# Queueing the norm and the cos/sin preparation in more parts, with the two engines' parts in different places

## What was changed

The norm's `app`, which issued the normalization on VectorE and the high bf16 copy on ScalarE in one part, is split into `app` and `high`. The high copy of half 0 is issued in the part of the second `app`, that of half 1 with the first `low`, so that the number of parts stays seven. A cos/sin chunk becomes seven parts instead of four: two empty places after the load instead of one, then the sum (VectorE), the Sin (ScalarE), the high copy (ScalarE) and the low part (VectorE) each in a part of its own. Both chunks of a group are put into the list at the end of s = 2; before, one at the end of s = 3 and one at the end of s = 4. Where the parts are called directly one after the other, as in the FFN, the order of instructions on each engine is the old one.

```diff
             def app(i):
-                t = ln_apply(halves[i], halves[i], LN_X, i, st["t"])
-                tok["xn", i] = (t,)
-                if split:
-                    hi = xnh[:, i * 1024:(i + 1) * 1024]
-                    ac.wait(t, tok.get("xt_done"))
-                    tok["xn", i] = (ac.inc(lambda e: e.activation(hi, halves[i], AF.Copy)),)
+                tok["xn", i] = (ln_apply(halves[i], halves[i], LN_X, i, st["t"]),)
+
+            def high(i):
+                hi = xnh[:, i * 1024:(i + 1) * 1024]
+                ac.wait(*tok["xn", i], tok.get("xt_done"))
+                tok["xn", i] = (ac.inc(lambda e: e.activation(hi, halves[i], AF.Copy)),)
...
-            return parts + [lambda: low(0), lambda: low(1)] if split else parts
+            if not split:
+                return parts
+            return parts[:4] + [lambda: (app(1), high(0)), lambda: (high(1), low(0)), lambda: low(1)]
...
-            return [lambda: trig_load(which, kc, a, b), lambda: None,
-                    lambda: trig_sum(which, a, b), lambda: trig_pair(which, kc, b)]
+            return [lambda: trig_load(which, kc, a, b), lambda: None, lambda: None,
+                    lambda: trig_sum(which, a, b), lambda: trig_sin(which, a, b),
+                    lambda: trig_high(b), lambda: trig_low(which, kc, b)]
...
         def trig_sum(which, a, b):
             dv.wait(tok["trig_in"])
             if which == 0:
-                ta = dv.inc(lambda e: e.scalar_tensor_tensor(a, a, HALF_PI_REST, b, op0=ALU.add, op1=ALU.add))
+                t = dv.inc(lambda e: e.scalar_tensor_tensor(a, a, HALF_PI_REST, b, op0=ALU.add, op1=ALU.add))
             else:
-                ta = dv.inc(lambda e: e.tensor_add(a, a, b))
-            ac.wait(ta, t_const)
+                t = dv.inc(lambda e: e.tensor_add(a, a, b))
+            tok["trig_sum"] = t
+
+        def trig_sin(which, a, b):
+            ac.wait(tok["trig_sum"], t_const)
             if which == 0:
-                tsn = ac.inc(lambda e: e.activation(b, a, AF.Sin, bias=cst[:, 0:1], scale=1.0))
+                t = ac.inc(lambda e: e.activation(b, a, AF.Sin, bias=cst[:, 0:1], scale=1.0))
             else:
-                tsn = ac.inc(lambda e: e.activation(b, a, AF.Sin))
-            tok["trig_sin"] = tsn
-
-        def trig_pair(which, kc, b):
+                t = ac.inc(lambda e: e.activation(b, a, AF.Sin))
+            tok["trig_sin"] = t
+
+        def trig_high(b):
             ac.wait(tok["trig_sin"], tok.get("o_free"), tok.get("trig_st"))
-            th = ac.inc(lambda e: e.activation(obf[:, 0:1024], b, AF.Copy))
+            tok["trig_hi"] = ac.inc(lambda e: e.activation(obf[:, 0:1024], b, AF.Copy))
+
+        def trig_low(which, kc, b):
+            th = tok["trig_hi"]
             dv.wait(th)
...
-                if s in (3, 4) and g > 0:
-                    t0 = (g - 1) * tpp + (s - 3) * (tpp // 2)
-                    for i in range(t0, t0 + tpp // 2):
-                        if i < 2 * KC:
-                            later += trig_chunk(i)
+                if s == 2 and g > 0:
+                    for i in range((g - 1) * tpp, min(g * tpp, 2 * KC)):
+                        later += trig_chunk(i)
```

## The program it belongs to

```python
x = L0_attn_x                                        # (16, 2048, 1024) f32
# sliding-window attention: 16 heads of 64, blocks of 256 rows, keys of the block and the one before
x = x + _layernorm(attn(_layernorm(x), wq, wk, wv, wo))
# FFN
h = _layernorm(x)
real = jnp.einsum('bti,io->bto', h, jnp.cos(theta + theta_noise))
imag = jnp.einsum('bti,io->bto', h, jnp.sin(phi + phi_noise))
x = x + _layernorm(jnp.sqrt(real * real + imag * imag))
```

## Where the time went without the edit

| what | value |
|---|---|
| time, median of three | 2736.85 us |
| profiled execution: its own time | 2736.3 us |
| profiled execution: span of the slowest core | 2734.7 us (cores 2724.3 to 2734.7) |
| TensorE busy (matmul) | 2610.6 us, 95% |
| VectorE busy | 1253.0 us, 46% |
| ScalarE busy | 885.6 us, 32% |
| GpSimd busy | 515.8 us, 19% |
| granted TensorE clock, mean over the span, by core | 0.983 to 0.988 |

### One profiled run, no edit

The page is one execution under the profiler, slowest core; times in us unless marked ns, Lnnn a source line. Parts: engine busy times, 40 slices in busy tenths (PEclk is TensorE's granted clock), DMA queues, the critical chain, the costliest instruction groups (busy, mean ns, idle before and its releaser), DMA issues.

```text
span 2734.7 us, 46503 instructions; the slowest of 8 cores (2724.3 to 2734.7 us)
## 1 busy us (share of the span) xinstructions
PE 2610.6 (95%) x16923; PEld 1576.1 (58%) x17088; DVE 1253.0 (46%) x2564; ACT 885.6 (32%) x2061; POOL 515.8 (19%) x676
## 2 busy tenths in 40 slices
PE   7899999999999998989999999999999999999998
PEld 6556575757465656656575757566644444444443
DVE  5445444445454444344444444444454443443442
ACT  4324342424242424233232323232333222221221
POOL 0112131222122122212121212212122110111111
PEclk9999999999999999999999999999999999999999
DMA  7111212212121221212101010202322433423332
GB/s 249 63 29 57 55 55 57 62 53 70 39 70 40 70 59 51 63 48 61 32 32 32 32 39 25 63 1 63 124 62 93 116 85 108 116 80 113 107 83 58
DMA packets 173777, 185.68 MB, mean 68 GB/s; under 512 B 131824, under 2 KB 132080, under 8 KB 173040
## 3 DMA queue, kind: packets, MB, share of 16 engines
q1 hardware_dynamic: 173552, 182.69, 22.9%
HBM read 109.25 MB, written 41.94 MB: 55 GB/s over the span
## 4 chain that ended last, share of the span: by engine, by line
PE 86%; DVE 5%; issue 4%; ACT 3%; DMA 2%; SPq 0%; DVEq 0%; ACTq 0%; POOL 0%; POOLq 0%
PE pb L653 24%; PE pb L287 18%; PE pb L328 13%; PE pb L362 12%; PE pb L427 7%; PE pb L504 5%; PE pb L468 5%; PE pb L562 2%; DVE stats L444 1%; DVE pb L442 1%; DMA r_sb<-thb 1%; DVE x_sb L190 1%; ACT p_sb L447 1%; DMA r_sb<-phb 1%; SPq L59 0%
## 5 line engine op out<-in xcount | busy, mean ns | idle before, releaser
L287 PE MATMUL pb<-xth,wreg 128*128 128x256 bf16 x3840 | 704.4, 276 | 27.5 <-ACT k_sb L306 27.5
L456 POOL TENSOR_SCALAR p_sb<-p_sb,stats 128x384 f32<-128x384 f32 (+2 forms) x512 | 339.1, 674 | 1382.9 <-DVE stats L452 776.5
L447 ACT ACTIVATE p_sb<-pb,stats 128x384 f32<-128x384 f32 (+2 forms) x512 | 286.2, 560 | 785.5 <-DVE stats L444 743.3
L287 PE MATMUL pb<-xtl,wreg 128*128 128x256 bf16 x1920 | 527.8, 275 | 0.0
L287 PEld LDWEIGHTS pb<-xth,wreg 128*128 128x128 bf16 x3840 | 378.2, 98 | 141.2 <-issue 94.3
L442 DVE TENSOR_TENSOR pb<-pb,mask_s 128x256 f32<-128x256 f32 (+1 forms) x512 | 209.9, 410 | 365.7 <-PE pb L427 365.5
L328 PE MATMUL pb<-wreg,xth 128*128 128x512 bf16 x979 | 309.5, 395 | 47.5 <-ACT q_sb L306 23.4
L653 PE MATMUL pb<-wreg,q_sb 128*128 128x512 bf16 x1505 | 331.2, 379 | 1.6
L362 PE MATMUL pb<-wreg,aoh 128*128 128x512 bf16 x995 | 302.1, 379 | 3.6 <-issue 2.4
L653 PE MATMUL pb<-wreg,xth 128*128 128x512 bf16 x1002 | 300.8, 379 | 1.5 <-issue 0.6
L444 DVE TENSOR_REDUCE stats<-pb 128x1 f32<-128x384 f32 (+2 forms) x512 | 272.8, 533 | 53.4 <-DVE pb L442 0.9
(11 more groups left out here) (63 smaller groups left out, 2505.4 us busy)
## 6 DMA issues: line engine op xcount, KB each, us to landing
x_sb<-x SPq DMA_DIRECT2D x64, 512.0 KB, 5.5
r_sb<-x SPq DMA_DIRECT2D x32, 512.0 KB, 5.2
x<-r_sb SPq DMA_DIRECT2D x32, 512.0 KB, 2.7
wreg<-x SPq DMA_DIRECT2D x32, 512.0 KB, 8.5
y<-wreg SPq DMA_DIRECT2D x64, 256.0 KB, 2.3
trig<-o_sb SPq DMA_DIRECT2D x32, 256.0 KB, 3.0
wreg<-trig SPq DMA_DIRECT2D x4, 2048.0 KB, 19.4
wreg<-wkT SPq DMA_DIRECT2D x4, 1024.0 KB, 14.1
```

What stands on the lines that cost most here:

```text
L287: e.matmul(bank[b][:, 0:256], a, r, start=s, stop=z)
L447: texp = ac.inc(lambda e, e2=e2, pu=pu, sc=sc: e.activation(pu, sc, AF.Exp, bias=stats[:, col + e2:col + e2 + 1], scale=1.0, accum_out=sta ...
L456: tok["p", e2, qs] = po.inc(lambda e, e2=e2, pu=pu: e.tensor_scalar(pu, pu, stats[:, col + 4 + e2:col + 5 + e2], 1.0, op0=ALU.mult, op1=AL ...
```

## Expected

TensorE was taken as the bound in the attention blocks. Waits of 27.5 and 43.3 us plus 32 us of slow matmuls gave 103 us at most; less a quarter, about 78 us, hence 2659 us, range 2632 to 2705.

## Measured

Faster: a run takes 3.1% less time than it did.

The kernel after takes 2646.8 us (median), the kernel before 2736.85 us; the ratio is 0.9693, with an interval of 0.9607 to 0.9779: faster by about 90 us by the medians, 60 to 108 us by the interval. The profiled execution took 2645.4 us, with cores from 2638.6 to 2643.8 us and a mean granted TensorE clock of 0.997 to 0.999, where the kernel before had 0.983 to 0.988.

What follows compares the result with a forecast made beforehand.

Steps and rivals of the forecast that it cites:

- Reading the bound: Attention blocks: TensorE is busy nearly throughout, and its few waits go straight into the end; 27.5 and 43.3 us.
- eight stalls at the cos/sin chunks: Second cos/sin chunk of groups 1 to 8: TensorE waits for an eviction behind the Sin, 27.5 us in all.
- fifteen at the norm: At the norm: TensorE waits 15 times, 43.3 us, with the q_sb eviction behind the second high copy.
- about 0.5 us of each norm stall to remain: At the norm: one copy instead of two ahead of the q_sb eviction leaves some 0.5 of roughly 3 us.
- The slow matmuls after a stall: TensorE runs slowly after each of the 23 stalls: about 1.4 us more each, 32 us in all.
- What was left out of the sum: A quarter of the 103 us, left out for what remains of waits and new ones behind table loads.
- The full sum: Both groups of TensorE waits plus slow matmuls: 27.5 + 43.3 + 32 = 103 us at most.
- the extra empty place lets the load land before its sum: Second cos/sin chunks: one more place between load and sum, where VectorE's sum sat idle 3.47 us.
- the Sin, one place behind the sum, lets evictions pass: Cos/sin chunks, ScalarE's queue: evictions go ahead of the Sin; part of the 27.5 us of stalls.
- The other side: Sin with table load lands before free evictions: 4 us stalls, twice in eight groups, about 2800 us; slower: chance 0.02.

## Afterwards

### Why the prediction was right

**The main cause.** The kernel became faster, from 2736.85 to 2646.8 us, because copies of matmul results that TensorE waited for (evictions) no longer stand in ScalarE's queue behind an instruction that itself waits for VectorE. Of the 90 us, 60 come from the norm and 30 from the cos/sin chunks: with the norm's new parts alone the kernel took 2676.7 us. In the norm it is the second high copy, which stood ahead of the last q eviction: with only that copy moved later, and the first left in its old place, the kernel with the new cos/sin parts took 2648.5 us, where the whole change takes 2646.8. The Trainium skill says that ScalarE's and VectorE's queues are strictly first in, first out ("TensorE: Matmul & The Clock Gate", section "Architectural detail: the array is 16× 32×32, not 1× 128×128"). The trace agrees: in the kernel before, the q eviction started only at 687.67 us, right behind the copy that had waited 1.34 us for its normalization.

**Reading the bound: right.** The prediction took TensorE's waits as time that goes straight into the end, in two lists: 27.5 us in eight stalls at the cos/sin chunks and 43.3 us in fifteen at the norm. After the change 0.8 us of these 70.8 us is left on the slowest core. It expected about 0.5 us of each norm stall to remain; almost nothing did: in the norm looked at, the eviction starts as soon as TensorE has the tile ready.

**The slow matmuls after a stall: right, in size too.** The prediction added 1.4 us for each stall, from twelve matmuls that took 2.72 us right after one and 1.31 us later. The granted clock of the kernel before shows it. The columns are the stretch, its length, busy time (instructions) of TensorE, its weight loads, VectorE, ScalarE and GpSimd, the granted clock, the DMA share and GB/s:

```profile
640.00:664.30 24.30, 24.30 (x225) 19.62 (x222) 11.37 (x23) 11.68 (x25) 5.46 (x6) 1.00 0.21 66
664.30:668.00 3.70, 0.21 (x3) 0.06 (x2) 2.53 (x5) 2.86 (x4) 0.00 (x0) 0.90 0.00 0
668.00:671.00 3.00, 3.00 (x16) 2.27 (x17) 0.17 (x1) 2.99 (x6) 0.20 (x1) 0.56 0.00 0
671.00:684.00 13.00, 13.00 (x122) 10.55 (x121) 9.95 (x22) 5.19 (x16) 4.83 (x6) 1.00 0.39 123
```

After 3.7 us with almost no matmul the next 3 us ran at a granted 0.56, close to the lower level of 1.2 GHz, and then TensorE was at full clock again. On the six cores whose traces have every matmul record, TensorE's busy time fell by 23 to 35 us, 30 us in the mean, where the prediction had 23 x 1.4 = 32. For the norm the sum was 43.3 + 15 x 1.4 = 64 us, and the run with the norm's new parts alone gained 60.

**What was left out of the sum: too much.** The full sum was 103 us; the prediction left out a quarter, 25 us, for remaining and new waits, and came to 2659. Measured were 90 us, so about 13 us were lost, most of it to new short waits: 11.8 us in the stretch of the cos/sin chunks on core 0. The largest of them, 7.1 us in seven places on the slowest core, are attention matmuls that wait for transposed probabilities; the one looked at closely is evicted by ScalarE right behind the Sin. That term was mis-sized; it puts the forecast 12 us above the time.

**Why the chunks got faster: half right.** The prediction gave two reasons: the extra empty place lets the load land before its sum, and the Sin, one place behind the sum, lets evictions pass. The first holds for the load and hardly for the time. With the place added and the hand-offs left together, VectorE's waits for the loads fell from 23.3 to 4.1 us, but the kernel took 2667.8 us, 9 us less than with the norm alone. The second is borne out, with one open end: with the hand-offs split and the second place not added the kernel took 2641.4 us, 35 us less than with the norm alone. In that kernel, as in the whole change, the chunks also enter the list earlier, and the earlier entry was not run apart from the split. The length of the Sin's wait for its sum is not enough to explain it. On core 0 the added place cut that wait from 51.0 to 28.7 us in all, and TensorE's waits in the stretch rose from 24.6 to 33.3 us; with the split it was still 16.5 us, up to 3.5 us at a time, and TensorE's waits were 5.5 us. What fits is the prediction's reason, that evictions pass ahead of the Sin: in the group looked at, the copy of the attention output stood behind the Sin without the split and ahead of it with the split. Since the change has the place, the split and the earlier entry, the forecast did not depend on which of them does it.

**The other side: it exists, smaller, and not where the prediction put it.** The table loads, 1.283 us each in every trace here, stayed as many as before, 40 on core 0. As the strongest case against itself the prediction named the Sin with its table load, which could now land before evictions that were free: two new stalls of 4 us in each of eight groups. They did not come. They appear, at about 1 us each, in the kernel that got the second empty place but kept sum and Sin in one part: sixteen waits of the score matmuls, 16.0 us. The Trainium skill gives about 1283 ns for a table load, which the trace confirms, and some 2.66 us in all for each switch, with a drain ("ScalarE: Activation LUTs", section "What ACT_TABLE_LOAD costs"). The trace does not show the drain as time of its own: in the kernel after, the Sin starts at 633.73 us, right at the end of the load that began at 632.44 us.

### What to carry to other kernels

In a queue that runs in order, look at what stands behind an instruction that waits, not only at what waits: if the result comes from another engine, issue the consumer one scheduling place after the producer, so that short instructions which free the banks that TensorE writes to go ahead. When a chain of such hand-offs has a late load at its head, giving the load more time may only move the waits, as here; run the parts of such a change apart before crediting one of them, the place in the list too. And price a stall of TensorE by its idle time and by the matmuls behind it at the lower clock.

### What the hardware showed that was not expected

Many short waits of TensorE cost less than fewer long ones of smaller sum. On core 0, the kernel with the norm's new parts and the empty place, but unsplit hand-offs, had 33.3 us of waits in the cos/sin stretch, none over 2.5 us, and a mean granted clock of 0.998; the kernel with the norm's new parts alone had 24.6 us, nearly all in eight waits of up to 4.4 us, and 0.992. The first is faster on that core, 2663.6 against 2668.0 us, although it waits 8.7 us more there: its matmuls took 2592.0 us in all instead of 2604.3, with no record missing in either trace. As an estimate, these 12.3 us are 1.5 us for each of the eight long stalls.

The second point is about loads. An empty place between a load and its consumer did not make the load leave earlier. In the kernel before, the load of the second chunk left right behind the stores of the chunk before it (656.99 after 656.15 us), whose buffers it needs, and VectorE's sum could start at 663.81. With the norm's new parts and the empty place added it left just so (638.82 after 637.98 us); the sum, at 645.64 us, stood later in VectorE's queue and so did not wait.
